# Two edge passes of a graph network kernel: the last six gathers left out, the block maxima stored in two parts

### What does this kernel compute?

```python
# first edge pass
msg = h_sparse[src]
summed = jax.ops.segment_sum(msg, dst, num_segments=n)
...
# second edge pass
scores = jnp.sum(q[dst] * k[src], axis=-1) * scale
scores = scores + (edge_weight[:, None] @ we + be)[:, 0]
seg_max = jax.ops.segment_max(scores, dst, num_segments=n)
exp_s = jnp.exp(scores - seg_max[dst])
denom = jax.ops.segment_sum(exp_s, dst, num_segments=n)
attn = exp_s / jnp.maximum(denom[dst], 1e-12)
message = v[src] * attn[:, None]
out = jax.ops.segment_sum(message, dst, num_segments=n)
```

### What does the change do?

FULL is the first chunk, rounded up to a whole trio, that holds no edge: 1626. The gathers of chunks 1626 to 1631 are left out in both passes, and with them the waits for them; the matrix products and scores of those chunks stay, on what their ring slots hold from before (all of it finite, and with no destination that counts). The last turn of the loop over 48 chunks is written out on POOL. The maxima of blocks 0 to 95 are stored ahead of the last 48 (now 42) gathers of the second pass, those of blocks 96 to 101 at the end.

```diff
+FULL = -(-E // (EC * TRIO)) * TRIO
...
-            def gather_pass(table_, i0, ring):
+            def gather_pass(table_, i0, ring, aside=None):
...
                         for k in range(8):
                             slot = (h * 8 + k) % ring
+                            if isinstance(it, int) and it * RING + h * 8 + k >= FULL:
+                                continue
...
-                plain_groups(po, NI, body)
+                if aside is None:
+                    plain_groups(po, NI - 1, body)
+                    body(NI - 1)
+                else:
+                    plain_groups(po, NI - 1, body)
+                    aside()
+                    body(NI - 1)
...
-            gather_pass(t_xn2, NGR + 1, RING)
-            po.wait_ge(ml_saved, NBLK)
-            for i in range(2):
-                nc.gpsimd.dma_start(t_m[i, :].rearrange("(k j) -> j k", j=B), msave[:, :, i],
-                                    allow_slow_non_contiguous=True).then_inc(rows_in, 16)
-            po.wait_ge(rows_in, 32)
+            def save_maxima(begin, end):
+                po.wait_ge(ml_saved, end)
+                for i in range(2):
+                    nc.gpsimd.dma_start(t_m[i, begin * B:end * B].rearrange("(k j) -> j k", j=B),
+                                        msave[:, begin:end, i], allow_slow_non_contiguous=True).then_inc(rows_in, 16)
+            gather_pass(t_xn2, NGR + 1, RING, lambda: save_maxima(0, NBLK - 6))
+            save_maxima(NBLK - 6, NBLK)
+            po.wait_ge(rows_in, 64)
...
-                    if cc % TRIO == 0:
+                    if cc % TRIO == 0 and not (isinstance(c, int) and c >= FULL):
                         pe.wait_ge(g_sem[cc % RING1 // TRIO], 48 * LAPS * it + 48 * (cc // RING1) + 48)
...
-                    if cc % TRIO == 0:
-                        earlier = 48 * LAPS * NI if cc < RING1 else 0
+                    if cc % TRIO == 0 and not (isinstance(c, int) and c >= FULL):
+                        earlier = 48 * (LAPS * NI - (cc >= FULL % RING1)) if cc < RING1 else 0
                         v.wait_ge(g_sem[cc // TRIO], earlier + it * 48 + 48)
...
-            v.wait_ge(rows_in, 64)
+            v.wait_ge(rows_in, 96)
```

### What does the profiler show before the change?

One profiled execution on the slowest core, in us unless ns is written; L12 is line 12 of the kernel. 1 busy time (PEld: TensorE's weight loads), 2 busy tenths in 40 slices (PEclk: granted clock), 3 DMA queues, 4 the chain that ended last, 5 costly groups with the idle time before them and its releaser, 6 DMA issues. The chain is left out here.

```text
span 6647.5 us, 108758 instructions
## 1 busy us (share of the span) xinstructions
PE 5326.2 (80%) x22641; PEld 4077.1 (61%) x22641; DVE 3178.6 (48%) x10747; ACT 2697.0 (41%) x7113; POOL 3670.2 (55%) x4218
## 2 busy tenths in 40 slices
PE   4567767665666669758889899989996799999999
PEld 2344444443444458636667677666664688888888
DVE  8722222211111134467777777666664444444443
ACT  4433333322323222114555555555554244444443
POOL 2477777777777723257777777777773211111110
PEclk7688898888887879879999999999997899999999
DMA  6444444455555533275555555555553211111010
GB/s 161 146 125 126 125 124 126 127 135 137 138 138 138 135 90 108 77 242 143 147 147 146 143 146 144 140 138 138 139 139 77 75 31 31 31 31 31 29 31 6
DMA packets 489451, 744.67 MB, mean 112 GB/s; under 512 B 117334, under 2 KB 372046, under 8 KB 488105
## 3 DMA queue, kind: packets, MB, share of 16 engines
q0 software_dynamic: 171232, 467.42, 26.0%
q1 hardware_dynamic: 310570, 266.73, 16.6%
q10 hardware_dynamic: 7200, 6.56, 0.3%
HBM read 593.23 MB, written 147.19 MB: 111 GB/s over the span
## 5 line engine op out<-in xcount | busy, mean ns | idle before, releaser
L1222 PE MATMUL psB<-reg 128*128 128x257 f32 x4896 | 1553.5, 412 | 359.0 <-DMA reg<-t_hs,sidx 294.9
L1031 POOL DMA_INDIRECT reg<-t_xn,sidx x1632 | 1545.3, 947 | 521.1 <-issue 469.6
L1031 POOL DMA_INDIRECT reg<-t_hs,sidx x1632 | 1547.0, 948 | 502.8 <-issue 475.5
L1222 PEld LDWEIGHTS psB<-reg 128*128 128x128 f32 x4896 | 901.2, 200 | 654.0 <-issue 308.3
L1481 PE MATMUL psA<-reg,fold 128*128 128x257 f32 x3264 | 1006.9, 390 | 136.3 <-DVE nb L2539 127.3
L2205 DVE TENSOR_TENSOR reg<-psT,slot_c 128x1024 f32<-128x1024 f32 x204 | 249.7, 1224 | 1579.4 <-PE psB L1222 1579.0
L2539 DVE SCALAR_TENSOR_TENSOR nb<-psA,reg 128x257 f32<-128x257 f32 x1632 | 665.9, 421 | 522.0 <-PE psA L1481 257.9
L1945 ACT COPY reg<-psB 128x257 f32<-128x257 f32 x1630 | 604.0, 371 | 734.7 <-PE psB L1222 708.6
L1222 PE MATMUL psA<-reg 128*128 128x257 f32 x1632 | 567.7, 466 | 384.1 <-DMA reg<-t_hs,sidx 369.1
L981 POOL TENSOR_TENSOR nb<-nb,half 128x1 f32<-128x1 f32 x300 | 162.6, 558 | 1150.6 <-DVE nb L2078 1149.8
L1481 PEld LDWEIGHTS psA<-reg,fold 128*128 128x128 f32 x3264 | 591.9, 190 | 325.8 <-DVE nb L2539 223.2
(11 more groups left out here) (441 smaller groups left out, 6674.6 us busy)
## 6 DMA issues: line engine op xcount, KB each, us to landing
t_sum<-reg SPq DMA_DIRECT2D x408, 128.5 KB
reg<-t_qk SPq DMA_DIRECT2D x1632, 16.1 KB
reg<-t_hs,sidx POOLq DMA_INDIRECT x1632
reg<-t_xn,sidx POOLq DMA_INDIRECT x1632
nb<-in_x SPq DMA_DIRECT2D x100, 128.0 KB, 4.0
nb<-t_xnT SPq DMA_DIRECT2D x100, 128.0 KB
nb<-t_xn2T SPq DMA_DIRECT2D x100, 128.0 KB
t_sum<-zrow SPq DMA_DIRECT2D x5, 1285.0 KB
```

The lines of the kernel that those rows point to most:

```text
L1031: nc.gpsimd.indirect_dma_start(out=GR[:, slot, 0:D], out_offset=None, in_=table_[:, :], in_offset=bass.IndirectOffsetOnAxis(ap=sidx[:, h, ...
L1222: return mm(psums[:, 0:D1], SEL[:, s, :], GR[:, ring_slot, :], start=True, stop=True)
```

### How fast was the old version?

| what | value |
|---|---|
| time, median of 3 | 6661.55 us (6646.11 to 6662.99) |
| profiled execution, its own time | 6649.43 us |
| its span | 6647.5 us |
| PE busy | 5326.2 us (80%) |
| POOL busy | 3670.2 us (55%) |
| DVE busy | 3178.6 us (48%) |
| gathers of the first pass (L1031, t_hs) | 1632, 948 ns mean, idle before them 502.8 us |
| gathers of the second pass (L1031, t_xn2) | 1632, 947 ns mean, idle before them 521.1 us |
| chain that ended last, share of POOL | 9% |

### What was expected?

Both edge passes were taken as set by the gathers POOL issues. Terms -3.3 - 3 - 10 + 5 gave about -11 us; with 6661.55 at the upper end of its runs, the forecast was 6648 us, range 6633 to 6661.

### What happened to the run time?

The kernel needs nearly the same time, 0.23% less.

| | before | after |
|---|---|---|
| time, median of 15 runs each | 6657.63 us | 6643.41 us |
| lowest to highest | 6646.11 to 6663.73 | 6636.18 to 6647.65 |
| ratio after/before, 95% interval | | 0.9977 (0.9970 to 0.9984) |
| profiled execution, its span | 6647.5 us | 6634.7 us |

The changed kernel is 0.23% faster, about 15 us by the ratio, with 11 to 20 us in the interval. It is small beside the 6650 us, but clear of the noise.

What follows compares the result with a forecast made beforehand.

Steps and rivals of the forecast that it cites:

- The padding: End of each pass: six gathers (7.5 us of POOL) go, their chunks are still worked off; saves 3.3 and 3 us.
- the price of a chunk: PE work per padding chunk behind the last landing: 0.70 us in the first pass, 1.11 us in the second.
- The tail of the second pass: End of second pass: waits for stores of maxima and chunk sums shrink to about 5 us; 10 us saved together.
- The first part of the maxima: Two stores ahead of the last 42 gathers: 2 us for issue, 3 us not regained after some 14 us crowding.
- the split: Maxima stored in two parts: 10 us saved in the tail, against 5 us for issue and lag not regained.
- the way to the slower side: Second pass: crowding stops gathers, nothing regained, POOL stalls on the ring, tail store-bound; about 6683 us; slower given 0.05.

Runs made afterwards that it cites:

- maxima row by row: The kernel before, with the maxima stored in 32 runs instead of 3264 single elements and their order not turned back: 6644.65 us, ratio 0.9985.
- only two parts: The changed kernel with all 1632 gathers issued in each pass, only the maxima stored in two parts: 6651.41 us, ratio 0.9998 to the kernel before.

### Why was the prediction right in direction and range, and which step missed?

The forecast was 6648 us: about 11 us of gain, and some 2 us more because the 6661.55 us known for the kernel before lay at the upper end of its runs. The kernel took 6643.41 us, 15 us faster than before by the ratio. The main cause of the measured gain is the six padding gathers left out at the end of each pass: with them alone left out, and the maxima stored as before, the kernel was already 12.6 us faster. They cost so much because their index lists all name the same row, which makes a gather slow. The sum of the forecast had three parts.

**The padding, forecast at 3.3 us in the first pass and 3 us in the second: too small by half. This is the step that missed.** With the six gathers of each pass left out and the maxima stored as before, the ratio was 0.9981 (0.9972 to 0.9990), 12.6 us (6.7 to 18.6) of 15.3 us for the whole change. With the padding left out of the first pass alone it was 7.3 us faster (1.3 to 13.3). The forecast gave up more than half of the 7.5 us of issue in each pass, since six more chunks would have to be worked off behind the last landing. Three things were wrong with that.

First, the gathers that are gone were the slowest ones. The last of the first pass was used 6.93 us after its start, and without the padding the last one is used 4.11 us after; in the second pass it was 8.45 us, and with the padding alone left out 5.17. The forecast had read 8.36 us for the last landing of the second pass and took nothing from it. The kernel before with nothing changed but the data, the padding indices spread over all rows instead of row 0, was 10.6 us faster (4.7 to 16.6) with all its gathers. That shows that 128 reads of one row are slow, and that this lay on the path at the end of both passes.

Second, the price of a chunk was too high. The 0.70 and 1.11 us of PE a chunk were averages over stretches in which PE also does other work, and in which the products of the first pass come singly behind waits. At the end of the first pass four products of two chunks take 1.03 us, with starts 0.87 us apart (2341.66, 2342.53 and 2343.39), so a chunk costs 0.43 us and six cost 2.6 us, not 4.2. In the second pass the last scores came 7.14 us after the last landing instead of 2.22 (5028.09 to 5035.23, and 5051.10 to 5053.32), 4.9 us for six chunks and not 6.7.

Third, the kernel before lost clock there. Behind its last landing of the first pass, after 3.46 us without a product, PE worked at a granted clock of 0.50, the lower of its two levels (1.2 GHz), and took 2.94 us for three chunks (2345.64 to 2348.58). The changed kernel, after 0.27 us without one, worked at 1.00 (2.4 GHz) and took 4.17 us for nine (2340.25 to 2344.42). So the six chunks added 1.2 us and not even 2.6. The clock is not the same in every trace: in the kernel with the first part stored a turn earlier, whose first pass is that of the changed kernel, it was 0.76 over these nine chunks (2337 to 2344), and the end of the pass took 22.20 us instead of 20.77. Behind the last landing of the second pass the granted clock was 0.56 before (5051 to 5054), and 1.00 with the padding alone left out (5028 to 5036).

Together the first pass gave back none of the 7.5 us of issue at its end (last gather to first transposed sum 22.66 us before, 20.98 with the padding alone left out), and the second about 1.6 (last gather to last scores 10.67 and 12.31).

**The tail of the second pass, forecast at 10 us saved: nearly held in the trace.** From the last scores to the scan over the blocks it took 26.60 us before and 17.08 after, 9.5 less. The two waits in it, forecast to shrink from over 15 us to about 5, measured 6.85 us for the last maxima and 7.38 for the store of sums. The cause forecast for it, the stores of single elements that crowd the DMA engines, was tested by storing the same bytes in 32 runs: POOL then waited 1.37 us instead of 15.86, and SP's store of sums, 15.29 us on the chain before, was off it. By the Trainium skill (DMA: Bandwidth & Descriptors, Rules for kernel authors) a non-contiguous last dimension becomes one descriptor per element, and one should rearrange so that it is contiguous; the two waits agree. The packets that the profile counts on that queue, 171232 before and 171200 with the runs, do not show the single elements one by one. After the change the store of sums ends last (7.38 us on the chain): the maxima are read back from 5062.60 in about 2.2 us, and the scan starts at 5066.94, so some 2 us of the shorter wait for the maxima bring nothing.

**The first part of the maxima, forecast to cost 2 us for its issue and 3 us of lag not regained: the sizes held in the trace, the second partly by luck.** The gap between two gathers grew by 1.95 us. One gather behind it landed after 13.40 us, PE was then busy 35.00 of 35.00 us, and the last scores came 15.61 us after the last gather instead of the 12.31 with the padding alone: 3.3 us. But the forecast's own terms, 14 us of crowding less 6 us regained, leave 8 and not 3. The lag was never 14 us: the sums of scores, one for each block of 16 chunks, came 14.96, 11.74 and 15.61 us after the start of their last gather in the changed kernel, against 6.10 and 5.34 before and 12.31 with the padding alone. That is a lag of 8.9, 6.4 and 3.3 us, so close to 6 us were regained. With the same part stored one turn of 48 gathers earlier the last scores came after 11.85 us, so it is the room behind the part that decides.

Splitting the maxima is thus worth 9.5 - 1.95 - 3.3, about 4 us in the trace. The timed runs don't resolve it: the split alone measured 1.3 us faster with an interval from 7.3 faster to 5.3 slower, and the whole change is 2.7 us better than its padding alone. The forecast had 5 us for the split and 6.3 for the padding; the total came out within range since only one of the two was mis-sized, by a factor of two, and the range was wider than that miss.

Of the way to the slower side, in which the crowding stops the gathers, nothing is regained and POOL stalls on the ring, only the first part showed: PE was busy 9.33 of 20 us behind the first part. Most of the lag was regained, and POOL issued its 42 gathers at a mean step of 1.26 us. The 6683 us given for that way are more than the terms of the forecast add up to.

What stays open: why the pace of the gathers differs by up to 0.005 us a step from one execution to the next, which moves a single trace by up to 8 us a pass, and what in the memory makes reads of one row slow.

### What carries over to other kernels?

Padding isn't free because its result is thrown away, and its index matters: lists filled with one row number gather slower than real data, and at the end of a pass that is on the path. What work behind the last landing costs is read from the last products of the trace, not from an average over the pass. A small store that turns the order is priced by its elements, not its bytes, and everything that uses the DMA engines meanwhile pays; lay it down in runs if the reader can do the turning (the run with 32 runs left the turning out, so its price is not measured), or else issue it where enough work follows to regain the lag.

### What did the runs show of the hardware that was not expected?

- Gathers of 128 times the same row of 1 KB: used 6.93, 7.64 and 7.78 us after their start at the end of the first pass in three kernels that have them (before, maxima row by row, only two parts), 2.81 us with the indices spread. The kernel before and the one with spread indices differ in nothing else. The last gathers that remain in the changed kernel, chunks 1624 and 1625, hold two edges and otherwise row 0 as well; they are used after 4.11 us, and whether they would be faster with other rows wasn't run.
- 3264 single elements, 13 KB in all, took 15.86 us of waiting and held up a store from another issuing engine for as long; in 32 runs 1.37 us. The 3072 of the first part, issued ahead of gathers, delayed one of them to 13.40 us.
- The pace of POOL's gathers, otherwise the steadiest row of the trace, was 1.2561 to 1.2611 us in the second pass over eight executions. That is worth up to 8 us a pass, and the reason to compare by timed runs and by the stretches behind the last gather.
- The granted clock of PE at the end of the first pass was 0.50 behind 3.46 us without a product in the kernel before, and 1.00 behind 0.27 and 1.68 us without one in two kernels without the padding. With the indices spread it was 0.50 behind gaps of 2.90 and 1.06 us, and in a third kernel without the padding it fell behind a gap of 1.64 us, to 0.59 while PE was busy (2338 to 2340). Three chunks took 2.94 us at 0.50 and nine took 4.17 us at 1.00.
